# Zero matmuls in TensorE's idle gaps, and an unsplit strided input for the first LSTM cell of levels 2 to 4

**Profile.** The page is one execution under the profiler, slowest core; times in us unless marked ns, Lnnn a source line. Parts: engine busy times, 40 slices in busy tenths (PEclk is TensorE's granted clock), DMA queues, the critical chain, the costliest instruction groups (busy, mean ns, idle before and its releaser), DMA issues.

```text
span 247.6 us, 4775 instructions; the slowest of 8 cores (245.0 to 247.6 us)
## 1 busy us (share of the span) xinstructions
PE 208.2 (84%) x1446; PEld 167.8 (68%) x1446; DVE 185.0 (75%) x658; ACT 162.7 (66%) x448; POOL 68.4 (28%) x93
## 2 busy tenths in 40 slices
PE   1999999999999989994999778786998896899600
PEld 1778978998886568864988557463766675789600
DVE  0478999899885588657546987969787847299993
ACT  2147788876944785755476434566889899877355
POOL 3000591113010223131421342260535020224363
PEclk9999999999999999996799999999999998899955
DMA  5899000000000000000000000000000000000022
GB/s 152 170 293 305 31 0 3 2 0 4 0 3 0 1 1 3 0 0 0 0 0 3 1 0 3 0 0 0 5 0 3 0 4 0 3 1 3 0 86 85
DMA packets 6860, 7.21 MB, mean 29 GB/s; under 512 B 1202, under 2 KB 5811, under 8 KB 6580
## 3 DMA queue, kind: packets, MB, share of 16 engines
q1 hardware_dynamic: 6544, 6.76, 9.7%
q10 hardware_dynamic: 292, 0.15, 0.2%
HBM read 5.85 MB, written 1.05 MB: 28 GB/s over the span
## 4 chain that ended last, share of the span: by engine, by line
PE 53%; DVE 23%; ACT 11%; issue 7%; POOL 2%; DMA 2%; POOLq 0%; DVEq 0%; ACTq 0%
PE bank L1030 7%; PE bank L997 5%; PE bank L999 4%; PE bank L998 4%; ACT raw L1256 4%; PE bank L1210 3%; PE bank L528 3%; DVE mlp_st L294 2%; DMA adjs<-in_adjs_dram 2%; PE bank L644 2%; PE bank L652 2%; PE bank L688 2%; PE bank L863 1%; ACT gate L1047 1%; PE bank L853 1%
## 5 line engine op out<-in xcount | busy, mean ns | idle before, releaser
L1047 ACT ACTIVATE gate<-bank,cols 128x512 f32<-128x512 f32 (+2 forms) x78 | 41.0, 563 | 19.5 <-PE bank L1030 13.5
L997 PE MATMUL bank<-token_high,W_high 128*128 128x512 f32 (+2 forms) x78 | 29.5, 378 | 5.6 <-DVE token_high L1096 3.1
L1030 PE MATMUL bank<-state,raw 128*128 128x256 f32 (+2 forms) x96 | 28.6, 443 | 0.0
L998 PE MATMUL bank<-token_high,W_low 128*128 128x512 f32 (+2 forms) x78 | 26.7, 342 | 0.0
L999 PE MATMUL bank<-token_low,W_high 128*128 128x512 f32 (+2 forms) x78 | 26.7, 342 | 0.0
L1256 ACT ACTIVATE raw<-bank,tr_top 128x128 f32<-128x128 f32 x64 | 22.7, 411 | 1.1 <-DVE tr_top L1353 1.1
L1030 PEld LDWEIGHTS bank<-state,raw 128*128 128x128 f32 x96 | 17.8, 193 | 6.6 <-issue 2.9
L1426 POOL TENSOR_TENSOR tr_rstd<-tr_var,half 128x4 f32<-128x4 f32 x12 | 12.5, 1042 | 35.2 <-DVE tr_var L309 35.2
L997 PEld LDWEIGHTS bank<-token_high,W_high 128*128 128x128 f32 x78 | 15.7, 201 | 9.5 <-issue 5.0
L986 POOL TENSOR_TENSOR gate<-gate 128x256 f32<-128x256 f32 (+2 forms) x12 | 10.8, 896 | 38.2 <-ACT gate L1047 38.2
L1053 ACT ACTIVATE gate<-cell 128x512 f32<-128x512 f32 (+2 forms) x22 | 11.1, 511 | 12.6 <-DVE cell L1079 9.6
(11 more groups left out here) (211 smaller groups left out, 550.8 us busy)
## 6 DMA issues: line engine op xcount, KB each, us to landing
raw<-in_lstm_dram SPq DMA_DIRECT2D x2, 1024.0 KB, 13.2
x<-in_xT_dram SPq DMA_DIRECT2D x4, 256.0 KB, 5.5
X<-in_x_dram SPq DMA_DIRECT2D x4, 256.0 KB, 8.2
out_dram<-x SPq DMA_DIRECT2D x8, 128.0 KB, 1.8
Wlate<-in_late_dram SPq DMA_DIRECT2D x1, 704.0 KB, 11.4
rep<-in_affine_dram SPq DMA_DIRECT2D x1, 384.0 KB, 13.3
Wfuse<-in_fuse_dram SPq DMA_DIRECT2D x2, 128.0 KB, 4.4
bg<-bpart SPq DMA_DIRECT2D x9, 0.5 KB, 1.7
```

The lines of the kernel that those rows point to most:

```text
L997: nc.tensor.matmul(bank(t, k, b, g), t["W_high"][:, q, g, :], high, start=True, stop=False)
L998: nc.tensor.matmul(bank(t, k, b, g), t["W_low"][:, q, g, :], high, start=False, stop=False)
L1030: nc.tensor.matmul(bank(t, k, b, g), t["raw"][:, 1, q * GATES + g, :], view(L["state"], k, b), start=False, stop=True) \
L1047: nc.scalar.activation(view(L["gate"][g], k, b), bank(t, k, b, g), ACT.Tanh if g == G else ACT.Sigmoid, bias=t["cols"][:, q * GATES + g:q ...
```

**Old kernel.**

| | before |
|---|---|
| median of 3 runs | 251.43 us (251.15 to 259.47) |
| the profiled execution's own time | 249.72 us |
| span of its slowest core | 247.6 us (cores 245.0 to 247.6) |
| TensorE matmul busy | 208.2 us (84%), 1446 instructions |
| TensorE weight load busy | 167.8 us (68%) |
| VectorE busy | 185.0 us (75%), 658 instructions |
| ScalarE busy | 162.7 us (66%), 448 instructions |
| GpSimd busy | 68.4 us (28%), 93 instructions |
| chain that ended last | TensorE 53%, VectorE 23%, ScalarE 11%, issue 7% |

**Task.**

```python
h = relu(einsum('ts,bsh->bth', adj, x @ Wg0 + bg0))
h = relu(einsum('ts,bsh->bth', adj, h @ Wg1 + bg1))
for p in range(1, MAX_SKIP + 1):
    nw = Tv // p
    wins = h[:, :nw * p, :].reshape(Bv * nw, p, Hd)
    last = _lstm_last(Wih[p-1], Whh[p-1], bih[p-1], bhh[p-1], wins)
    h = h.at[:, arange(nw) * p + (p - 1), :].set(last)

def step(carry, x_t):                      # of _lstm_last, from h = c = 0
    g = x_t @ Wih.T + h @ Whh.T + bias
    i, f, gg, o = split(g, 4)
    c = sigmoid(f) * c + sigmoid(i) * tanh(gg)
    h = sigmoid(o) * tanh(c)
```

**Patch.** A tile `idle` of zeros is made, and `fill` multiplies it by itself, 512 columns at a time, into a bank that is not yet in use: 9 times ahead of the first product, 8, 4 and 3 times ahead of the token products 9, 11 and 15, 4 times ahead of three masks of the attention, and 4 times ahead of the first MLP product. The first cell of the levels 2, 3 and 4 is not split any more: it multiplies the full-precision weight by the strided view of H. The two buffers for the split parts are used in turn by the cells that are still split. The operations of all engines stand in a new order.

```diff
@@ the order of TensorE, the part around the levels 3 and 4 @@
...
-    token_products:18 state_products:11 state_products:18 token_products:13 state_products:13 token_products:20
-    state_products:20 token_products:15 t_turn_h:0 token_products:17 state_products:17 t_turn_h:1 token_products:19
-    t_spread:0 t_project:0 state_products:19 token_products:21 state_products:21 t_mask:0 t_mask:1 t_mask:2 t_mask:3
...
+    state_products:12 token_products:7 state_products:7 token_products:14 fill_products:9 token_products:9
+    token_products:16 fill_products:11 state_products:16 token_products:11 state_products:11 token_products:18
+    state_products:18 token_products:13 state_products:13 token_products:20 state_products:20 fill_products:15
+    token_products:15 t_turn_h:0 token_products:17 state_products:17 t_turn_h:1 token_products:19 t_spread:0
...
@@ -416,8 +416,17 @@
 B_G, B_ROWS, B_EIG = (5, 4), 3, 1

 
+def fill(nc, t, bank, count):
+    for _ in range(count):
+        nc.tensor.matmul(bank, t["idle"][:, 0, :], t["idle"][:, :, :], start=True, stop=True)
+
+
 def setup_tensor(nc, pe, t, s):
     b_G, b_rows, b_eig = [t["psum"][n] for n in B_G], t["psum"][B_ROWS], t["psum"][B_EIG]
+
+    def first_fill(_):
+        pe.wait_ge(s["idle_ready"], 1)
+        fill(nc, t, b_G[0][:, :, :], 9)

     def fuse(j):

@@ -439,12 +448,15 @@
         for j in range(2):
             x = nc.tensor.matmul(b_rows[:, j, :], t["W1gT"], t["avec"][:, j, :], start=True, stop=True)
         x.then_inc(s["summed"], 1)
-    return dict(fuse=fuse, sum_squares=sum_squares, fuse_layer_1=fuse_layer_1)
+    return dict(first_fill=first_fill, fuse=fuse, sum_squares=sum_squares, fuse_layer_1=fuse_layer_1)

 
 def setup_vector(nc, dve, t, s):
     vec = nc.vector
     b_G, b_rows, b_eig = [t["psum"][n] for n in B_G], t["psum"][B_ROWS], t["psum"][B_EIG]
+
+    def idle(_):
+        vec.memset(t["idle"][:, :, :], 0.0).then_inc(s["idle_ready"], 1)

     def copy_fused(j):
         dve.wait_ge(s["products_done"], j + 1)
@@ -498,7 +510,7 @@
         dve.wait_ge(s["late_loaded"], t["late"])
         vec.tensor_scalar(t["Wx"][:, 1, :], t["Wx"][:, 1, :], float(HD) ** -0.5, None, ALU.mult).then_inc(s["Wq_scaled"], 1)
     return dict(copy_fused=copy_fused, symmetric=symmetric, norm_square=norm_square,
-                first_power=first_power, add_rows=add_rows, masks=masks, copy_fused_1=copy_fused_1,
+                idle=idle, first_power=first_power, add_rows=add_rows, masks=masks, copy_fused_1=copy_fused_1,
                 scale_Wq=scale_Wq)

 
@@ -926,6 +938,25 @@
     return sum(len(gates_of(n)) for n in range(k))

 
+def is_split(k):
+    p, _, i = CELLS[k]
+    return p == 1 or i > 0
+
+
+SPLIT = [k for k in range(len(CELLS)) if is_split(k)]
+
+
+def slot(k):
+
+    return SPLIT.index(k) % 2
+
+
+def slot_free(k):
+
+    n = SPLIT.index(k)
+    return gates_before(SPLIT[n - 2] + 1) if n > 1 else 0
+
+
 def kept_before(k):
     return sum(CELLS[n][2] > 0 for n in range(k))

@@ -974,9 +1005,10 @@
     def split_high(c):

         k, b = cell(c)
-        after(pool, s["gate_done"][b], gates_before(k - 1))
-        pool.wait_ge(s["token_low"][b], k)
-        nc.gpsimd.tensor_copy(view(L["token_high"][k % 2], k, b), tokens(t, k, b)).then_inc(s["token_high"][b], 1)
+        after(pool, s["gate_done"][b], slot_free(k))
+        pool.wait_ge(s["hidden"][b], k - CELLS[k][2])
+        pool.wait_ge(s["token_low"][b], SPLIT.index(k))
+        nc.gpsimd.tensor_copy(view(L["token_high"][slot(k)], k, b), tokens(t, k, b)).then_inc(s["token_high"][b], 1)

     def fresh_part(c):

@@ -987,13 +1019,18 @@
     return dict(split_high=split_high, fresh_kept=fresh_part)

 
+LSTM_FILL = {9: 8, 11: 4, 15: 3}
+MASK_FILL = {4: 4, 5: 4, 8: 4}
+UP_FILL = 4
+
+
 def lstm_tensor(nc, pe, t, s):
     load, gcn, s = s, s["gcn"], s["lstm"]
     L = t["lstm"]

     def products(k, b, g, stop):
         q = CELLS[k][0] - 1
-        high, low = (view(L[n][k % 2], k, b) for n in ("token_high", "token_low"))
+        high, low = (view(L[n][slot(k)], k, b) for n in ("token_high", "token_low"))
         nc.tensor.matmul(bank(t, k, b, g), t["W_high"][:, q, g, :], high, start=True, stop=False)
         nc.tensor.matmul(bank(t, k, b, g), t["W_low"][:, q, g, :], high, start=False, stop=False)
         return nc.tensor.matmul(bank(t, k, b, g), t["W_high"][:, q, g, :], low, start=False, stop=stop)
@@ -1010,8 +1047,15 @@
             pe.wait_ge(gcn["h2_ready"], NG // 2)
         if k == 3 and b == 1:
             pe.wait_ge(load["lap_ready"], 1)
-        pe.wait_ge(s["token_high"][b], k + 1)
-        pe.wait_ge(s["token_low"][b], k + 1)
+        if not is_split(k):
+            pe.wait_ge(s["hidden"][b], k)
+            after(pe, s["gate_ready"][b], gates_before(k))
+            for g in gates_of(k):
+                nc.tensor.matmul(bank(t, k, b, g), t["raw"][:, 0, (CELLS[k][0] - 1) * GATES + g, :], tokens(t, k, b),
+                                 start=True, stop=True).then_inc(s["gate_done"][b], 1)
+            return
+        pe.wait_ge(s["token_high"][b], SPLIT.index(k) + 1)
+        pe.wait_ge(s["token_low"][b], SPLIT.index(k) + 1)
         if b == 0:
             pe.wait_ge(load["lw"]["low"], CELLS[k][0])
         after(pe, s["gate_ready"][b], gates_before(k))
@@ -1019,6 +1063,11 @@
             m = products(k, b, g, first)
             if first:
                 m.then_inc(s["gate_done"][b], 1)
+
+    def fill_products(c):
+        k, b = cell(c)
+        after(pe, s["gate_ready"][b], gates_before(k))
+        fill(nc, t, t["psum"][LSTM_BANKS[b][0]][:, :, :], LSTM_FILL[c])

     def state_products(c):
         k, b = cell(c)
@@ -1029,7 +1078,7 @@
         for g in gates_of(k):
             nc.tensor.matmul(bank(t, k, b, g), t["raw"][:, 1, q * GATES + g, :], view(L["state"], k, b), start=False, stop=True) \
                 .then_inc(s["gate_done"][b], 1)
-    return dict(token_products=token_products, state_products=state_products)
+    return dict(token_products=token_products, fill_products=fill_products, state_products=state_products)

 
 def lstm_scalar(nc, act, t, s):
@@ -1092,13 +1141,13 @@

         k, b = cell(c)
         after_tokens(dve, every, k, b)
-        after(dve, s["gate_done"][b], gates_before(k - 1))
-        vec.tensor_copy(view(L["token_high"][k % 2], k, b), tokens(t, k, b)).then_inc(s["token_high"][b], 1)
+        after(dve, s["gate_done"][b], slot_free(k))
+        vec.tensor_copy(view(L["token_high"][slot(k)], k, b), tokens(t, k, b)).then_inc(s["token_high"][b], 1)

     def split_low(c):
         k, b = cell(c)
-        dve.wait_ge(s["token_high"][b], k + 1)
-        vec.tensor_tensor(view(L["token_low"][k % 2], k, b), tokens(t, k, b), view(L["token_high"][k % 2], k, b), ALU.subtract) \
+        dve.wait_ge(s["token_high"][b], SPLIT.index(k) + 1)
+        vec.tensor_tensor(view(L["token_low"][slot(k)], k, b), tokens(t, k, b), view(L["token_high"][slot(k)], k, b), ALU.subtract) \
             .then_inc(s["token_low"][b], 1)
     return dict(fresh_part=fresh_part, kept_part=kept_part, hidden=hidden, split_first=split_first, split_low=split_low)

@@ -1180,6 +1229,11 @@
             pe.wait_ge(lstm["gate_ready"][1], gates_before(len(CELLS)))
         after(pe, s["probs_ready"], (g - 1) * HEADS + h + 1)
         nc.tensor.matmul(t["psum"][h][:, :, :], t["identb"][:, :], over(t["head_mask"][:, :]), start=True, stop=True)
+
+    def fill_mask(n):
+        g, h = divmod(n, HEADS)
+        pe.wait_ge(s["probs_ready"], (g - 1) * HEADS + h + 1)
+        fill(nc, t, t["psum"][h][:, :, :], MASK_FILL[n])

     def scores(g):

@@ -1234,7 +1288,7 @@
         x.then_inc(s["o_done"], 1)

     return dict(t_turn_h=turn_h, t_spread=spread_x, t_project=project_h, t_turn_x1=turn_x1, t_queries=queries, t_keys=keys,
-                t_values=values, t_mask=mask, t_scores=scores, t_turn_probs=turn_probs, t_mix=mix,
+                t_values=values, t_mask=mask, t_fill=fill_mask, t_scores=scores, t_turn_probs=turn_probs, t_mix=mix,
                 t_turn_inv=turn_inverse, t_out=project_out)

 
@@ -1463,6 +1517,12 @@
         for k in range(PART):
             x = nc.tensor.transpose(t["psum"][B_TURN][:, k, :], t["x2"][:, i * PART + k, :], t["ident"][:, :])
         x.then_inc(s["turned"], 1)
+
+    def fill_up(i):
+        b = i % 2
+        pe.wait_ge(tr["probs_ready"], (NG - 1) * HEADS + B_UP[b][1] + 1)
+        after(pe, s["gelu_ready"], i * 2 - 2)
+        fill(nc, t, t["psum"][B_UP[b][0]][:, :, :], UP_FILL)

     def up(i):
         b = i % 2
@@ -1487,7 +1547,7 @@
                                      skip_group_check=True)
         x.then_inc(s["down_done"], 1)

-    return dict(m_turn=turn, m_up=up, m_down=down)
+    return dict(m_turn=turn, m_up=up, m_fill=fill_up, m_down=down)

 
 def mlp_scalar(nc, act, t, s):
```

More of the change, by code:

```diff
@@ L85 @@
[L85 to L89, removed]
@@ new lines @@
+    turn_probs:5 values:6 turn_x:7 mix:5 scores:7 turn_probs:6 sum_diagonal:14 values:7 squaring:14 mix:6
```

(65 more changed lines are left out.)

100 lines of the change are left out of this document (25 added, 75 removed).

**Forecast.** TensorE was taken to set the pace in LSTM levels 2 to 4: 251.4 - 1.1 - 1.0 - 2.0 - 0.7 + 2.1 + 0.7 = 249.4 us, taken as 248.9 us for the fitted orders; range 245.9 to 251.6 us.

**Outcome.** The kernel now needs 0.87% more time.

The change made the kernel slower: ratio to before 1.0087, 95% interval 1.0063 to 1.0112, with a median of 253.50 us (253.26 to 253.69, 4 runs) against 251.43 us. The forecast was 248.9 us. The ratio leaves disturbed executions out.

A forecast was written before the change was run, and what follows sets the result against it.

The forecast's parts named there:

- the price of the strided read: First cells of LSTM levels 2 to 4: unsplit full-precision products add 2.1 us together on a full TensorE.
- strongest risk: Unsplit first cells: strided input doubles the products' time, kernel about 259 us; slower by over 2% had chance 0.04.
- the splits that leave the path: LSTM: removing six first-cell splits saves about 1.1 us once, perhaps 1 us more at the other level changes.
- The zero matmuls: The 31 later fills cost about 0.23 us each; most lie in waits, 0.7 us falls on the path.
- The 2.0 us for the clock in the LSTM: Fills keep the clock up, giving back about 2.0 us of the 2.6 us between the cores.
- The 0.7 us for the MLP's clock: Undoing the second clock fall, to 0.50 near 209 us, gives back 0.7 us, ScalarE being saturated there.
- lies under the first loads: Start of the kernel: the nine first zero matmuls lie under the first loads; no cost in the sum.
- count as nothing: All engines: the new orders of operations were counted as nothing in the sum.
- fitted to the shorter chain: Orders fitted to the shorter chain: the forecast was taken as 248.9 us instead of the summed 249.4 us.
- the 0.86 of the forecast: An unsplit full-precision product of 512 columns takes 0.86 us, against 0.70 us for three split passes.

**Why the prediction was wrong.**

**The main cause: the price of the strided read.** The change lets the first cell of the LSTM levels 2 to 4 multiply a full-precision weight by a strided view of its input, where three fast products on a split copy did the work before. The forecast priced these products like dense ones and put 2.1 us for them. The pace of TensorE's records gives 0.90, 0.88 and 0.91 us for 512, 336 and 256 columns with strides of 8, 12 and 16 bytes, against 0.70, 0.47 and 0.35 us for the three split passes: 6 x (2.69 - 1.52) = 7.0 us. When the same products read dense columns and nothing else was changed, the LSTM, from its first token product to its last state product, took 91.7 us on every core instead of 94.9, and the kernel 250.49 us (5 executions, 246.37 to 251.12), where the changed kernel takes 253.4 to 253.5 us and before 251.4 to 251.7. No other term that was taken out alone gave back as much. The forecast named the strided read as its strongest risk, but as a doubling of all widths, with 259 us (its own 11.2 us on top of 248.9 gives 260.1) and a chance of one in twenty-five; measured, the stride is nearly free at 8 bytes and doubles the time at 16.

The Trainium skill ("SBUF — State Buffer", "Door 1: The DMA port swizzle") says that SBUF has 16-byte lines and that full bandwidth needs at least two hits in a line. The trace agrees in the main: at a stride of 8 bytes (two hits) a record takes 0.45 us against 0.43 dense, at 16 bytes (one hit) 0.455 against 0.215. The same section reckons a stride of up to 4 fp32 as free; at a stride of exactly 4 fp32 the measured 2.1 times decides.

**The waits saved were mis-sized too, to the other side.** The forecast put 2.1 us for the splits that leave the path (1.1 and 1.0), on a TensorE that it called full. With the orders of before, no zero matmul and only the unsplit cells, TensorE's idle time in the LSTM fell from 9.5 to 4.1 us while its work rose by 5.9 us, and the LSTM took 92.4 us, against 91.9 on the cores of before whose clock held there. The strided read thus ate what the shorter waits gave, but it alone did not put the kernel above before: this kernel took 252.24 us, ratio 1.0015 (0.9978 to 1.0052). The next steps did.

**The zero matmuls were put at 0.7 us and called mostly hidden.** With the fifteen of the LSTM taken out, that stretch went from 94.9 to 93.0 us on every core and the kernel to 251.83 us, level with before (251.69). Each takes 0.22 us there (8 in 1.73 us). The first eight hold TensorE 1.26 us past the moment when its next input is ready, which eats the 1.1 us won by dropping the split. They kept no clock: without them it stayed at 1.00 there. The 93.0 us is still 0.6 us more than with the unsplit cells in the old order, so the new order of the LSTM costs and does not win.

**The 2.0 us for the clock in the LSTM was there, but not as a gain by itself.** The forecast read it off two cores of before, of which one ended 2.6 us later than the other at a lower mean clock. Of these 2.6 us, 1.4 us is the input x, which landed later on the slower one. The clock's fall at 113 us cost the slower one 1.8 us in the LSTM and the one near 209 us 0.6 us, but the faster one had a fall at 166 us and was 1.3 us slower in the attention (56.94 against 55.69). With the unsplit cells alone the fall at 113 us went and one of 6.8 us came at 167 on six of the eight cores; against the cores of before with the long fall at 113 us the LSTM gained 1.3 us and the attention, from the last LSTM product to the last exponential, lost 2.6. In the changed kernel no fall remains there; whether its later fills or its order prevent it was not tried. The 0.7 us for the MLP's clock did not come: from the last exponential to TensorE's last product it is 21.5 us where it was 21.7 on the cores with that fall and 21.1 on those without.

**The first fill "lies under the first loads", the new orders "count as nothing".** Both steps missed; the forecast even took 0.5 us off because the orders are fitted to the shorter chain. The nine zero matmuls ahead of the first product take 3.7 to 4.0 us and hold the first weight product until 4.5 to 5.0 us (3.3 to 5.0 before). In the profiled execution the clock they raised is kept on the five cores where x lands by 6.7 us. On the three where it lands after 7.7 us the next products take up to twice as long. Core 0 and then core 7 of the changed kernel:

```profile
6.15 1.10 PE L656 MATMUL bank<-x,Gqk 128*128 128x512 f32 x2 [0.59 <-DMA x<-in_xT_dram]
...
7.95 1.13 PE L664 MATMUL bank<-Gvo,x 128*128 128x128 f32 x8 [0.36 <-DVE Gvo L466]
...
9.77 0.38 PE L540 MATMUL bank<-power 128*128 128x128 f32 x2
```

```profile
7.80 2.00 PE L656 MATMUL bank<-x,Gqk 128*128 128x512 f32 x2 [2.69 <-DMA x<-in_xT_dram]
...
10.71 2.04 PE L664 MATMUL bank<-Gvo,x 128*128 128x128 f32 x8 [0.26 <-DVE Gvo L466]
...
14.25 0.59 PE L540 MATMUL bank<-power 128*128 128x128 f32 x2
```

The first squaring (L540) starts 3.6 us after the first key product (L656) on one core and 6.5 us after it on the other. The kernel's time is that of its slowest core, so the late one counts. In one execution of the changed kernel no core had a span over 247.1 us, and the kernel took 249.26 us; in all the others at least one core had over 251, and it took 253.3 to 253.7.

The new orders themselves cost ahead of the LSTM. From the first key product to the first token product the changed kernel without the first fill took 56.3 to 57.6 us, before 55.0 to 55.7, with a cold start in both; its time stayed at 253.63 us. With the whole old order up to the graph convolution, on another chip, 1.8 us came back ahead of it without the first fill and 1.3 us with it, but 2 us were lost where the two orders met. Putting back only the first 18 us of the old order won at most 0.4% (252.95 us beside 253.41). Which operations between there and the graph convolution cost the time stays open.

**What was right.** The clock falls of before went away, the split left the path, and the product of 512 columns cost 0.90 us, near the 0.86 of the forecast. VectorE had 6.6 us less work; what that alone was worth no run shows.

The sum, on the slowest cores of two executions (251.6 us against 247.6): x 0.9 us later, 2.4 us more to the first token product, 1.3 us more in the LSTM, 0.4 us less in the attention, 0.2 less in the rest, 4.0 us in all. The ratio of 1.0087 says 2.2 us for the typical execution; the profiled one of before was a short one (249.72 us).

**What to carry to other kernels.**

Price a moving operand by its stride, not only by its columns: here a strided full-precision read took 1.5 to 2 times its dense time at 12 and 16 bytes, and more than the three split passes that it replaced. Before gaps are filled, find the one that really lets the clock fall, and check that it is still there after the rest of the change; a fill in a gap that has closed is plain work. And when spans differ between cores, look at where each core lost its clock, and at when its inputs landed, before the difference is booked as a gain.

**What the runs showed of the hardware.**

- Full-precision products of 512, 336 and 256 columns that reach over the same 4 KB of each partition, at strides of 8, 12 and 16 bytes, all took 0.88 to 0.91 us; dense ones took 0.86, 0.57 and 0.43 us.
- In this kernel a fall of the clock did not go away with its wait: with the wait at 113 us closed, six of eight cores fell to 0.50 at 167 us instead, for 6.8 us, and the two others for 3.4 us. In the profiled execution of before every core had one of the two falls, and none had both.
- On one of the chips used all cores were granted 0.81 in the LSTM, for 15 us on four cores and 20 to 24 us in all on the others, with TensorE busy 13.87 of 14 us, and before took 253.74 us there against 251.4 to 251.7 elsewhere. The Trainium skill ("TensorE: Matmul & The Clock Gate", Part 1) tells of a limiter that sets 13/16 of the clock once three cores of a die run dense matmuls; 0.81 is that ratio. In the other profiled executions all eight cores ran the same products and none was granted 0.81; there the measurement decides.
- The mean granted clock of a core does not show a cold start: a core with the highest mean, 0.982, took 2.04 us for its first key product, where another took 1.10.
- The landing of the first piece of x differed by up to 2.5 us between cores of one execution (key product at 6.0 to 8.5 us), with loads that the change did not touch.
